# Loading 22 adjacency tiles of a masked graph-attention kernel by converting DMAs of GpSimd's

**Profiler page.** The page is one execution under the profiler, slowest core; times in us unless marked ns, Lnnn a source line. Parts: engine busy times, 40 slices in busy tenths (PEclk is TensorE's granted clock), DMA queues, the critical chain, the costliest instruction groups (busy, mean ns, idle before and its releaser), DMA issues.

```text
span 167.8 us, 3173 instructions; the slowest of 8 cores (164.3 to 167.8 us)
## 1 busy us (share of the span) xinstructions
PE 142.3 (85%) x868; PEld 45.0 (27%) x868; DVE 140.7 (84%) x205; ACT 122.9 (73%) x133; POOL 88.4 (53%) x77
## 2 busy tenths in 40 slices
PE   0499297889499999698989999899999999999950
PEld 0345133322122323131322332322422212223120
DVE  0699789698777987698999997999979999997364
ACT  3140866467869994969999899699998878896311
POOL 3029800292604842707891824886593997697200
PEclk9999959999879999789999999999999999999996
DMA  4999999999999999999999999993000000000001
GB/s 102 247 282 294 378 319 318 347 331 349 344 324 291 330 310 332 339 312 326 291 289 341 317 300 335 338 359 155 0 0 6 0 0 0 2 4 0 0 0 63
DMA packets 10320, 36.39 MB, mean 217 GB/s; under 512 B 1216, under 2 KB 1472, under 8 KB 10304
## 3 DMA queue, kind: packets, MB, share of 16 engines
q1 hardware_dynamic: 10224, 36.18, 66.6%
q10 hardware_dynamic: 80, 0.02, 0.1%
HBM read 35.93 MB, written 0.26 MB: 216 GB/s over the span
## 4 chain that ended last, share of the span: by engine, by line
PE 38%; DMA 35%; ACT 8%; issue 6%; DVE 5%; SPq 4%; DVEq 1%; ACTq 0%
DMA adj_slots<-adj 35%; PE acc L796 22%; PE dens L809 11%; ACT weights L384 4%; DVE weights L589 3%; ACT codes L354 3%; SPq L273 3%; PE spread L767 2%; SPq L269 1%; PE acc L823 1%; DVE codes L576 1%; PE spread L782 1%; ACT shift_rows L371 1%; PE dens L818 1%; DVE codes L531 0%
## 5 line engine op out<-in xcount | busy, mean ns | idle before, releaser
L319 POOL TENSOR_TENSOR codes<-codes,shift_rows 128x512 int32<-128x512 int32 x52 | 72.0, 1402 | 51.7 <-ACT shift_rows L371 28.8
L589 DVE SCALAR_TENSOR_TENSOR weights<-u_rows,v_cols,codes 128x1024 f32<-128x1024 f32 x64 | 79.7, 1274 | 2.2 <-POOL codes L319 1.4
L384 ACT ACTIVATE weights<-weights,bias_cols 128x1024 f32<-128x1024 f32 x64 | 71.9, 1142 | 11.8 <-DVE weights L589 11.1
L796 PE MATMUL acc<-weights,ent_sb 128*64 128x512 f32 x256 | 66.9, 622 | 4.3 <-ACT weights L384 4.1
L354 ACT ACTIVATE codes<-adj_slots 128x1024 bf16<-128x1024 int32 x37 | 37.9, 1048 | 12.4 <-DMA adj_slots<-adj 12.4
L809 PE MATMUL dens<-weights,ones 128*32 128x512 f32 x256 | 35.2, 624 | 0.0
L796 PEld LDWEIGHTS acc<-weights,ent_sb 128*64 128x64 f32 x256 | 15.2, 137 | 42.5 <-issue 42.0
L531 DVE TENSOR_SCALAR codes<-adj_slots 128x1024 bf16<-128x1024 int32 x27 | 19.6, 739 | 4.0 <-DMA adj_slots<-adj 3.9
L767 PE MATMUL spread<-codes,ladder 128*64 128x512 bf16 x128 | 18.4, 383 | 0.0
L723 PE MATMUL acc<-ent_sb,ones 128*128 128x512 f32 x16 | 10.8, 837 | 1.5 <-DMA ent_sb<-ent 1.5
L809 PEld LDWEIGHTS dens<-weights,ones 128*32 128x32 f32 x256 | 5.1, 109 | 21.5 <-issue 21.1
(11 more groups left out here) (102 smaller groups left out, 85.3 us busy)
## 6 DMA issues: line engine op xcount, KB each, us to landing
adj_slots<-adj SPq DMA_DIRECT2D x64, 512.0 KB, 14.3
ent_sb<-ent SPq DMA_DIRECT2D x4, 512.0 KB, 7.9
xs<-x SPq DMA_DIRECT2D x1, 256.0 KB, 3.5
out<-result SPq DMA_DIRECT2D x2, 128.0 KB, 1.8
params_sb<-params ACTq DMA_DIRECT2D x1, 16.5 KB, 3.7
```

Source lines behind the costliest of these rows:

```text
L319: pool.tensor_tensor(slot, slot, shift_rows[:, b % 2, :].bitcast(I32), ALU.add).then_inc(masked_pool, 1)
L384: nc.scalar.activation(w, w, ACT.Exp, bias=bias_cols[:, s:s + 1]).then_inc(weights_ready, 1)
L589: dve.scalar_tensor_tensor(out=weights[:, s % W_SLOTS, :], in0=u_rows[:, :], scalar=v_cols[:, s:s + 1], in1=codes[:, s % CODE_SLOTS, :], o ...
L796: last = pe.matmul(acc[b % 2][h * F:(h + 1) * F, :], ent[:, s, :], weights[:, s % W_SLOTS, h * BANK:(h + 1) * BANK], start=(s == FIRST[b]) ...
```

**Timings so far.**

- time, median of 3 runs: 171.49 us (170.42 to 172.44)
- the profiled execution: its time / span of its slowest core: 169.6 us / 167.8 us
- TensorE matmul busy: 142.3 us (85%)
- VectorE busy: 140.7 us (84%)
- ScalarE busy: 122.9 us (73%)
- GpSimd busy: 88.4 us (53%)
- DMA, whole span: 36.39 MB, mean 217 GB/s
- chain that ended last: PE 38%, DMA 35%, ACT 8%, issue 6%, DVE 5%

**Task.**

```python
h = jnp.maximum(_layernorm(x, axis=-1), 0.0)
Wh, We = h @ W, entity_embs @ W
scores = (Wh @ a1)[:, None] + (We @ a2)[None, :]        # 8192 x 8192
e = jnp.where(scores > 0, scores, 0.2 * scores)
e = jnp.where(adj > 0, e, -9e15)                        # adj: 8192 x 8192 int32
attention = jax.nn.softmax(e, axis=1)
h_prime = attention @ entity_embs + h
return x + jax.nn.elu(h_prime)
```

**Patch.** 22 of VectorE's 27 tiles (those from tile 16 on) no longer pass through an integer slot. GpSimd issues a DMA for each that reads int32 from HBM and writes bf16 into the tile's code slot, and VectorE clamps the slot in place. GpSimd issues them in its own program order, at step `CAST_STEP[c]`, in front of that step's mask: three at step 0 (tiles 18, 19, 21), one at step 3, three at step 5, two at step 10, four at step 18, the last at step 33. The other 42 tiles keep SyncE's queue and the ten integer slots.

```diff
+CASTS_FROM = 16
+CAST = [c >= CASTS_FROM and not CODE_ON_ACT[c] for c in range(NJ)]
+PLAIN = [c for c in range(NJ) if not CAST[c]]
+CAST_STEP = [max(CODE_STEP[c] - 7, c - CODE_SLOTS + 4, 0) if CAST[c] else NJ for c in range(NJ)]
+
+def place_of(c):
+    return PLAIN.index(c) % ADJ_SLOTS
...
+        cast_here = [sem(f"cast_here{k}") for k in range(CODE_SLOTS)]
...
-            for c in range(NJ):
-                if c >= ADJ_SLOTS:
-                    wait_coded(sp, c - ADJ_SLOTS)
-                sp.dma_start(adj[:, c % ADJ_SLOTS, :], adj_in[c]).then_inc(adj_here[c % ADJ_SLOTS], 16)
+            for k, c in enumerate(PLAIN):
+                if k >= ADJ_SLOTS:
+                    wait_coded(sp, PLAIN[k - ADJ_SLOTS])
+                sp.dma_start(adj[:, place_of(c), :], adj_in[c]).then_inc(adj_here[place_of(c)], 16)
...
+            def load_cast(c):
+                wait_code_slot(pool, c)
+                pool.dma_start(codes[:, c % CODE_SLOTS, :], adj_in[c]).then_inc(cast_here[c % CODE_SLOTS], 16)
+
             for s in range(NJ):
                 b = BLOCK_OF[s]
+                for c in range(NJ):
+                    if CAST_STEP[c] == s:
+                        load_cast(c)
                 if MASK_ON_POOL[s]:
...
             def make_code(c):
-                dve.wait_ge(adj_here[c % ADJ_SLOTS], 16 * (c // ADJ_SLOTS + 1))
-                wait_code_slot(dve, c)
-                dve.tensor_scalar(codes[:, c % CODE_SLOTS, :], adj[:, c % ADJ_SLOTS, :], 1.0, 0.0,
-                                  ALU.min, ALU.max).then_inc(coded_dve, 1)
+                slot = codes[:, c % CODE_SLOTS, :]
+                if CAST[c]:
+                    loads = [n for n in range(c + 1) if CAST[n] and n % CODE_SLOTS == c % CODE_SLOTS]
+                    dve.wait_ge(cast_here[c % CODE_SLOTS], 16 * len(loads))
+                    dve.tensor_scalar(slot, slot, 1.0, 0.0, ALU.min, ALU.max).then_inc(coded_dve, 1)
+                else:
+                    dve.wait_ge(adj_here[place_of(c)], 16 * (PLAIN.index(c) // ADJ_SLOTS + 1))
+                    wait_code_slot(dve, c)
+                    dve.tensor_scalar(slot, adj[:, place_of(c), :], 1.0, 0.0, ALU.min, ALU.max).then_inc(coded_dve, 1)
```

More of the change, by code:

```diff
@@ L350, in make_code @@
             def make_code(c):
-                act.wait_ge(adj_here[c % ADJ_SLOTS], 16 * (c // ADJ_SLOTS + 1))
+                act.wait_ge(adj_here[place_of(c)], 16 * (PLAIN.index(c) // ADJ_SLOTS + 1))
                 wait_code_slot(act, c)
-                nc.scalar.activation(codes[:, c % CODE_SLOTS, :], adj[:, c % ADJ_SLOTS, :], ACT.Sign,
+                nc.scalar.activation(codes[:, c % CODE_SLOTS, :], adj[:, place_of(c), :], ACT.Sign,
                                      bias=-1.0, scale=2.0).then_inc(coded_act, 1)
```

**Estimate beforehand.** The prediction took transfers to set the pace until 112 us and TensorE after that. It added 3 us for late plain tiles to 171.5 us and took off 1 us for VectorE, giving 173.5 us, range 168.5 to 180.

**After the run.** The edit cost 6.1% of the run time.

The kernel took 181.46 us (median of 4 runs, 179.91 to 183.21), against 171.97 us for the kernel before beside it: a ratio of 1.061, with a 95% interval of 1.052 to 1.070. Some of the runs fell into a slower state, and every ratio here compares the fast runs alone, so it can differ from the quotient of the medians. The kernel is slower by 9.5 us. The profiled execution took 182.08 us, with a span of 180.3 us on its slowest core.

A forecast was written before the change was run, and what follows sets the result against it.

The forecast's parts named there:

- three converted tiles will lie ready early: Transfer-bound stage: GpSimd's tiles 18, 19 and 21 get ahead while plain ones come later; 4.8 us, about 3 us staying.
- The recovery: TensorE from 34 to 74 us: its 5.6 us of idle time takes up 2 us of the 4.8 us delay.
- the sum: Whole kernel: 171.5 us, plus 3 us for late plain tiles, minus 1 us for VectorE's saved conversions, gives 173.5 us.
- VectorE's credit of 1 us: VectorE: dropping 22 conversions, 16 us at the very most, was credited with 1 us off the time.
- The last tile at about 112 us again, and with it the same tail.: End of transfers: bytes read from HBM unchanged, so last tile at about 112 us and the same tail after it.
- The other side, a higher rate from fewer bytes written.: Transfers up to 112 us: rate rises from 326 to some 345 GB/s, stage 4 us shorter, 168 us; faster by over 1% 0.22.

**Why the prediction was wrong in size.**

The prediction said: slower by 2 us, to 173.5 us, from a second queue that makes plain tiles late. The direction and the mechanism were borne out; the time, 181.5 us, lay outside the range of 168.5 to 180. Two steps failed: the early lag was taken for that of three tiles where it is that of seven, and the later tiles were put at nothing.

**The main cause.** Tiles that GpSimd issues for later steps share the transfer engines with the plain tiles that ScalarE and VectorE need first, so those come late, steps 0 to 10 stretch, and TensorE starves. Step 10 starts at 67.6 us after and at 55.2 before. When seven of the tiles were loaded through GpSimd's queue as plain int32, with no conversion anywhere, step 10 started at 65.2 us, while the bytes from 28 to 58 us came at 331 GB/s against 329 before and the waits for plain tiles rose from 5.2 to 12.8 us. With all 22 converted and only those seven issued later, the ratio to the kernel before fell from 1.061 to 1.025. The order is in the trace: the first three converted tiles, issued between 21.0 and 22.3 us, landed at 30.6, 33.7 and 37.0 us, while plain tile 10, issued at 16.4 us, landed at 36.1 us; in the kernel before it was issued at 17.7 us and landed at 31.8 us. The Trainium skill, in "DMA: Bandwidth & Descriptors", section "Queues, rings and completion order", says that each transfer engine takes turns between the queues that have work for it, packet by packet; these landing times agree with it.

**The step that failed: "three converted tiles will lie ready early", 4.8 us, of which 2 are taken up.** At step 0 this was right: three had been issued, and step 0 started 4.4 us late (3.2 us against a second trace of the kernel before). But it counted only tiles 18, 19 and 21, and seven were issued by 43.7 us, before VectorE reached step 3. With the seven alone converted step 10 started 9.0 us late, with the same seven loaded as plain int32 10.0 us, and in the whole change 12.4 us. The 16 engines spent 1.66 us on a converted tile (20.3% of 180.3 us over 22), so seven are 11.6 us by estimate; this gives the size of the lag, and no more than that, as tiles 18, 19 and 21 are used before step 10.

**The recovery.** I expected TensorE's idle time from 34 to 74 us, 5.6 us, to give 2 us back. In that stretch TensorE stood idle 11.1 us after, and the granted clock fell from 0.91 to 0.79, so the idle time grew and took nothing up. The lag shrank later, from 12.4 us at step 10 to 8.4 at step 38, and grew to 10.4 at step 63. That the difference is 2 us is luck.

**The later tiles were left out of the sum.** The 15 tiles from 34 on, converted alone, cost 1.3% (0.5 to 2.1) and put step 63 at 158.6 us; the seven early ones alone cost 1.6% (0.6 to 2.5) and put it at 159.4; the kernel before has it at 153.6 and 154.3 in two traces, the change at 164.0. By these steps the two halves add up to the whole, about 5 us each. The later tiles cost in two ways. They too get ahead of plain tiles: alone, they start step 10 3.7 us late and step 18 5.9 us late. And some land late: in the change VectorE waited 2.04 us for one at 112.4 us on the slowest core, and TensorE stood still for 3.78 us behind it; TensorE standstills of 2.4 to 3.8 us between 110 and 117 us, each behind such a wait, appear on four of the eight cores.

By the timed ratios the halves don't add up: 1.6 and 1.3 per cent against 6.1. By this measure the seven alone cost 2.8 us, close to the 3 us of the sum. Part of the gap is that the time is that of the slowest core. By the middle one of the eight cores, averaged over the same runs, the kernel before took 168.3 us, the seven alone 172.5 and the fifteen alone 171.4: 4.2 and 3.1 us more. The slowest core of the kernel before lay 3.1 us above its middle one, that of the seven 1.7 us. The rest of the gap is open. The halves were timed beside a kernel before of 173.62 us, the change beside one of 171.97, and the kernel before measured against itself gave 1.008 (1.000 to 1.015).

**VectorE's credit of 1 us.** VectorE's codes shrank by 4.9 us (19.6 to 14.7), and none of it can be seen in the time. From 34 to 74 us VectorE was busy 26.19 us and 33.22 before: it had more time to spare, not less.

**"The last tile at about 112 us again, and with it the same tail."** In the trace of the slowest core the last tile landed at 117.7 us before and at 119.2 after. So it was not at 112 us, but that the change moves it little was right, and it did not help: step 38, with which the codes end, starts 8.4 us late (121.7 against 113.3 us).

**The other side, a higher rate from fewer bytes written.** It did not come: all packets took 115.4 us of the 16 engines for 30.62 MB written, and 111.8 us for 36.39 MB before. Conversion isn't needed for the small rise: with the seven plain loads and none converted the sum was 66.0% of 173.5 us, 114.5 us. The same page of the Trainium skill, section "Where 436 GB/s comes from", says that between HBM and SBUF the HBM side is the limit; that agrees with a packet time that doesn't fall when only the SBUF side shrinks.

Whether converting itself costs the 15 later tiles anything was not tried.

**What to carry to other kernels.**

In this kernel, with the transfers as the limit, a second queue added no bandwidth (331 and 329 GB/s from 28 to 58 us); it changed the order in which tiles arrive. An estimate of how late the others get is the number of tiles that the second queue has in flight ahead of their need, times the time of one tile on all transfer engines. Three at 1.66 us are 5.0 us, and step 0 was 3.2 to 4.4 us late; seven are 11.6 us, and step 10 was 9.0 to 12.4 us late. So count them over the whole stage, and not at its start alone. Moving the issue steps trades one wait for the other: with the seven early tiles at 3 steps ahead, issuing the later ones up to 11 steps ahead gave a ratio of 1.046, 3 steps ahead 1.055, and 7 steps ahead 1.025 (this last one on another chip).

**What the runs showed of the hardware.**

- A DMA that converts int32 to bf16 gained nothing from writing half the bytes: it took 1.66 us of the 16 engines for a 512 KB tile, against 78.8 us / 24.64 MB x 0.524 MB = 1.68 us for a plain tile in the same kernel. On GpSimd's queue, with seven tiles alone, it was 1.70 us converted (6.9% of 172.8 us over 7) and 1.49 us plain (6.0% of 173.5 us over 7), one trace each.
- Issuing one from GpSimd held that engine for 570 ns (mean of 22), and the tile landed 13.0 us later (median), while SyncE's plain tiles took 18.4 us.
- The clamp in place, bf16 to bf16 over 128x1024, took 416 ns (median); int32 to bf16 took 683 ns in the kernel before.
- The granted clock was lower where TensorE stood idle more: 0.79 from 34 to 74 us with TensorE 28.89 of 40 us busy, and 1.00 from 74 to 112 us with 36.81 of 38 us busy.
